# Value products of a graph-attention kernel directly behind a score shot, with their followers half a tile on

## The chip, the cores and the metric

One Trainium2 chip, one of its cores. The metric is the device time of one execution in microseconds; the times are the median of three runs. Engines are named as in the profile: PE is TensorE's matmuls, PEld its weight loads, DVE VectorE, ACT ScalarE, POOL GpSimd, SP the queue that issues most DMAs.

## The reference

For 16 graphs of 1024 nodes with 256 features: a layer norm, attention of 8 heads of 32 features with a 0/1 adjacency mask, the output projection added to x; then a second layer norm, whose result feeds a graph-attention router over a million edges and four experts. Cut to the part that the change touches:

```python
Q, K, V = (proj(Wq, bq), proj(Wk, bk), proj(Wv, bv))        # of layernorm(x), 8 heads of 32
scores = jnp.einsum('bhnd,bhmd->bhnm', Q, K) * SCALE
scores = jnp.where(adj[:, None, :, :] == 0, -jnp.inf, scores)
out = jnp.einsum('bhnm,bhmd->bhnd', softmax(scores), V)
x = x + jnp.einsum('bno,po->bnp', out, Wo) + bo
h = layernorm(x).reshape(M, Dc) @ W_gat                      # M x 16, 4 heads of 4
a_src, a_dst = (h * att_src).sum(-1), (h * att_dst).sum(-1)  # 4 + 4 coefficients per node
```

## The kernel before, in words

All is computed in float32. Five phases follow each other (`build`), and the change is in the first alone, `attention_phase`, which writes x after attention, its transposed second norm and a table of h with the eight coefficients per node. The others sort the edges and sum the messages while experts run on TensorE, and mix the experts.

The attention phase works on 128 **tiles** of 128 query nodes, eight per graph. A tile has eight **units**, one per head: 128 queries against 1024 keys, u = 8T + k in the code, k from 0 to 7. Each engine has one queue, written out by hand as a loop over the tile T and inside it over k (ScalarE, VectorE) or over s from 0 to 3 (TensorE, two units per turn); which work of which tile is done at which k or s is what the order of the work is made of. Semaphores join them.

The path of a pair of units is: a **score shot**, `scores(n)` (L729), four concurrent 32-row matmuls twice, into PSUM banks 0 to 3 for units 2n and 2n + 1; per unit VectorE's `mask_and_maximum` (L473) adds the mask, takes the row maximum and writes to `sc`, of which there are four (`SCR`); ScalarE's `exponential` (L379) is in place; TensorE's `transposed` (L738), eight 128x128 transposes, writes to banks `T0` and `T0 + 1`, and ScalarE's `take_transposed` (L386) copies both banks at once to one of the six `pT` (`PTR`). `transposed(u)` waits for the copy of unit u - 1:

```python
            def transposed(u):
                pe.wait_ge(s_exp, u + 1)
                if u:
                    pe.wait_ge(s_pc, u)
```

Four units later `weighted_values(q)` (L750), the **value products**, multiplies four `pT` with V: 32 matmuls of 32 output rows into bank 6. A score shot n waits until VectorE has read unit 2n - 1.

Around this, once per tile, through bank 6 or bank 7: `first_transposes` (L699) of the normalized x of tile T + 10, copied by ScalarE's `take_xnT` (L359); `project` (L708), one of eight Q and K projections of a graph, copied by `take_projection` (L375); `values` (L715), V of a tile, to VectorE's `take_values` (L462); `reciprocals` (L757), the softmax sums spread by a transpose, used by `scale_output` (L487) on what `take_output` (L393) copied; `output_projection` (L771), to `add_residual` (L494); `second_transposes` (L777), copied by `take_xn2T` (L400); `gat_rows` (L764), to `take_table` (L511), which in a graph's last tile also makes the coefficients (L516, L517). Since there are only two banks for these, each waits for the copy of the one in front of it on its bank.

TensorE's turn at s is the shot of the next pair, `transposed(2n)`, one of these pieces, `transposed(2n + 1)`, and in two turns one piece more. VectorE also has edge work (`edges_within`) in all graphs but those of the "cells" stage; GpSimd then scatters.

Of the kernel before, what the change touches and what calls it, by code (L numbers as in the profile page):

```python
# [5 lines left out]
P = 128  # L6
# [73 lines left out]
def attention_phase(nc, d, B):  # L80

    signals = []
    with ExitStack() as ctx:
# [87 lines left out]
        def _(sp):  # L171
# [70 lines left out]

            for T in range(TILES + 6):
                at = T - EDGE_WORK.index("buckets") * TN
# [17 lines left out]
                if 0 <= j < TILES and j % 4 == 3:  # L262
                    half = j // 4
                    sp.wait_ge(s_xn2T, j + 1)
                    sp.dma_start(d.xnT[half // 2, :, :, half % 2 * 512:half % 2 * 512 + 512], xn2T[:, half % 2, :, :]).then_inc(s_xnTo[half % 2], 16)
                j = T - 5
                if 0 <= j < TILES and j % TN == TN - 1:
# [84 lines left out]
        def _(act):  # L352
# [58 lines left out]
            for T in range(TILES + 4):  # L411
                for k in range(H):
                    u = H * T + k
                    if u < UNITS:
                        exponential(u)
                    if k == 2 and 1 <= T <= TILES:
                        take_output(2 * T - 1)
                    if k == 3 and T + LEAD < TILES:
                        take_xnT(T + LEAD)
                    if k == 4 and T + KQ_LEAD < TILES:  # L420
                        take_projection(T + KQ_LEAD)
                    if k == 6 and T < TILES:
                        take_output(2 * T)
                    if k == 7 and 0 <= T - 3 < TILES:
                        take_xn2T(T - 3)
                    if 1 <= u <= UNITS:
                        take_transposed(u - 1)

        @block.vector
        def _(dve):  # L430
# [75 lines left out]
            def take_table(R):  # L506
                b, t = R // TN, R % TN
                dve.wait_ge(s_h, R + 1)
                if t == 0 and b >= 2:
                    dve.wait_ge(s_tabo[b % 2], 16 * (b // 2))  # L510
                dve.tensor_copy(tab[:, b % 2, t, 0:GC], ps[:, B6, 2 * P:2 * P + GC]).then_inc(s_tab, 1)  # L511
                if t == TN - 1:
                    dve.wait_ge(s_tab, R + 1)
                    mine = tab[:, b % 2, :, :]
                    for n in range(2):
                        link(dve.tensor_tensor(tmp16[:, :, :], mine[:, :, 0:GC], att[:, n, None, :].to_broadcast([P, TN, GC]), ALU.mult))  # L516
                        link(dve.tensor_reduce(mine[:, :, GC + 4 * n:GC + 4 * n + 4], tmp16[:, :, :].rearrange("p t (h e) -> p t h e", h=4),  # L517
                                               AX_X, ALU.add))
                    dve.sem_inc(s_tabs, 1)
# [131 lines left out]
            for j in range(LN_LEAD):  # L651
                first_norm(j)
                first_measure(j + 1)
                if j >= 3 and j - 3 < V_LEAD:
                    take_values(j - 3)
            for T in range(TILES + 5):
                for k in range(H):
                    u = H * T + k
                    if u < UNITS:
                        mask_and_maximum(u)  # L660
                    if k == 1:
                        if 0 <= T - 2 < TILES:
                            add_residual(T - 2)
                        if T >= 1 and T + V_LEAD - 1 < TILES:
                            take_values(T + V_LEAD - 1)
                        if 1 <= T <= TILES:
                            invert(T - 1)
                    if k == 2:
                        if 0 <= T - 3 < TILES:
                            second_norm(T - 3)  # L670
                        if 0 <= T - 2 < TILES:
                            second_measure(T - 2)
                    if k == 4:
                        if T + LN_LEAD < TILES:
                            first_norm(T + LN_LEAD)
                        if T + LN_LEAD + 1 < TILES:
                            first_measure(T + LN_LEAD + 1)
                    if k == 6 and T + 2 < TILES:
                        make_mask(T + 2)
                    if k == 5:  # L680
                        if 1 <= T <= TILES:
                            scale_output(T - 1)
                        if 0 <= T - 4 < TILES:
                            take_table(T - 4)
                    if u < UNITS:
                        edges_within(u // 64, u % 64)
# [5 lines left out]
        def _(pe):  # L692
# [107 lines left out]
            for T in range(TILES + 4):  # L800
                for s in range(4):
                    n = 4 * T + s
                    if n + 1 < SHOTS:
                        scores(n + 1)
                    if n < SHOTS:
                        transposed(2 * n)
                    if s == 0 and 1 <= T <= TILES:
                        pe.wait_ge(s_vt, min(T + V_LEAD - 1 + 1, TILES))
                        weighted_values(2 * T - 1)
                    if s == 1:  # L810
                        if T + KQ_LEAD < TILES:
                            if T + LEAD < TILES:
                                pe.wait_ge(s_xnT, T + LEAD + 1)
                            else:
                                pe.wait_ge(s_x1, T - 1)
                            project(T + KQ_LEAD)
                        if 1 <= T <= TILES:
# [6 lines left out]
                        if 1 <= T <= TILES:  # L824
                            reciprocals(T - 1)
                    if s == 2 and T < TILES:
                        if T >= 1:
                            pe.wait_ge(s_o, T)
                        if T >= 4:
                            pe.wait_ge(s_tab, T - 3)  # L830
                        weighted_values(2 * T)
                    if s == 3:
                        if 1 <= T <= TILES:
                            if T >= 3:
                                pe.wait_ge(s_xn2T, T - 2)
                            else:
                                pe.wait_ge(s_kqc, T + KQ_LEAD + 1)
                            output_projection(T - 1)
                        if T + V_LEAD < TILES:
                            pe.wait_ge(s_oc, 2 * T + 1)  # L840
                            values(T + V_LEAD)
                    if n < SHOTS:
                        transposed(2 * n + 1)
                    if s == 0 and T + LEAD < TILES:
                        if T >= 2:
                            pe.wait_ge(s_x1, T - 1)
                        elif T == 1:
                            pe.wait_ge(s_kqc, T + KQ_LEAD)
                        else:
                            pe.wait_ge(s_xnT, LEAD)  # L850
                        first_transposes(T + LEAD)
                    if s == 2 and 0 <= T - 3 < TILES:
                        pe.wait_ge(s_kqc, min(T + KQ_LEAD + 1, TILES))
                        if T <= TILES + 1:
                            pe.wait_ge(s_x1, T - 1)
                        second_transposes(T - 3)
    nc.clear_and_free_semaphores(signals)
# [1041 lines left out]
```

## Time and profile before

| what | us |
|---|---|
| median of three runs | 5010.98 (5010.02 to 5012.82) |
| the profiled execution, its own time | 5013.61 |
| its span, from first to last instruction | 5011.9 |
| TensorE busy (matmuls) | 4698.1, 94% |
| VectorE busy | 3659.4, 73% |
| ScalarE busy | 2784.8, 56% |
| GpSimd busy | 1991.1, 40% |

The attention phase is some 2880 us of the span. Busy time of TensorE is modelled from its pipeline, and two groups can overlap by some 0.1 us, so lengths of work are best taken from start to start. ScalarE's idle time ahead of the pT copies is put down to TensorE, and VectorE's ahead of the maxima to the score shots.

### The profile page before, as it was taken

The page shows a single profiled execution, that of the slowest core. Times are in us where ns is not written, and L with a number is a line of the kernel's source. Part 1 is how long each engine was busy: PE and PEld are TensorE (multiplying, and loading weights), DVE is VectorE, ACT ScalarE, POOL GpSimd, SP SyncE. Part 2 cuts the span into 40 slices and gives each one's busy share as a digit, 9 for nine tenths or more (in the row PEclk, how much of TensorE's full clock was granted, in tenths as well). Part 3 has the DMA queues.
Part 4 walks back from the last instruction along what each step waited for, and adds up shares of the span by engine and source line. Part 5 has one row for each costly group of instructions (what it writes and reads, how often), then busy time and mean ns, then how long its engine had stood idle before and what let it go on. Part 6 is the DMA issues. An engine that isn't in the chain of part 4 may idle for free. (4 is left out here: it accounts for less than half of the span.)

```text
span 5011.9 us, 105154 instructions
## 1 busy us (share of the span) xinstructions
PE 4698.1 (94%) x41612; PEld 3255.0 (65%) x41612; DVE 3659.4 (73%) x6947; ACT 2784.8 (56%) x4288; POOL 1991.1 (40%) x2479
## 2 busy tenths in 40 slices
PE   6999999999999999999999889999999999949998
PEld 3666666666666666666666656666666666626665
DVE  4988888896666666679998777778777757726555
ACT  3888888888888888888888711111111113112211
POOL 1111111116777777740110067777777752200000
PEclk9999999999999999999999999999999999979999
DMA  2122211111121121212111142222222321082454
GB/s 86 50 63 62 63 53 56 53 45 53 50 55 51 46 53 53 53 47 57 53 45 47 36 101 55 59 55 59 59 55 55 55 40 39 35 92 100 178 206 151
DMA packets 237000, 328.67 MB, mean 66 GB/s; under 512 B 101216, under 2 KB 165984, under 8 KB 233440
## 3 DMA queue, kind: packets, MB, share of 16 engines
q1 hardware_dynamic: 187360, 295.31, 19.8%
q0 software_dynamic: 49152, 26.63, 3.8%
q8 instruction: 334, 5.47, 0.5%
q14 instruction: 154, 1.26, 0.1%
HBM read 201.54 MB, written 103.47 MB: 61 GB/s over the span
## 5 line engine op out<-in xcount | busy, mean ns | idle before, releaser
L473 DVE CUSTOM_DVE_ANT_0 sc<-ps,mb 128x1024 f32<-128x1024 f32 x1024 | 1245.9, 1221 | 530.7 <-PE ps L729 305.3
L386 ACT ACTIVATE pT<-ps 128x1024 f32<-128x1024 f32 x1024 | 1048.4, 1024 | 403.0 <-PE ps L738 371.8
L738 PEld LDWEIGHTS ps<-ident,sc 128*128 128x128 f32 x8192 | 893.7, 141 | 500.4 <-issue 487.0
L925 ACT ACTIVATE x_hid<-x_ps,x_b 128x512 f32<-128x512 f32 x512 | 351.0, 687 | 1487.0 <-PE x_ps L916 1486.9
L379 ACT ACTIVATE sc<-sc,top 128x1024 f32<-128x1024 f32 x1024 | 1168.3, 1141 | 11.0 <-DVE top L473 10.3
L738 PE MATMUL ps<-ident,sc 128*128 128x128 f32 x8192 | 1099.9, 277 | 35.9 <-ACT pT L386 7.0
L1080 POOL DMA_INDIRECT m_G<-tab_scratch,m_arena x768 | 904.7, 1178 | 263.1 <-issue 226.8
L916 PE MATMUL x_ps<-x_xT,x_w 128*128 128x512 f32 x2048 | 925.1, 599 | 75.9 <-PEq L1434 67.8
L934 PE MATMUL x_ps<-x_w,x_hid 128*128 128x256 f32 x4096 | 937.2, 381 | 0.0
L934 PEld LDWEIGHTS x_ps<-x_w,x_hid 128*128 128x128 f32 x4096 | 766.4, 190 | 150.6 <-issue 59.6
L291 POOL TENSOR_SCALAR var<-mv 128x1 f32<-128x1 f32 x256 | 70.1, 274 | 1632.1 <-DVE mv L441 1631.4
L310 POOL DMA_INDIRECT cells_scratch<-skey,sidx x624 | 618.2, 991 | 216.4 <-issue 216.4
L916 PEld LDWEIGHTS x_ps<-x_xT,x_w 128*128 128x128 f32 x2048 | 384.9, 192 | 484.7 <-issue 466.0
L729 PE MATMUL ps<-k,qf 32*128 32x512 f32 x2048 | 578.3, 641 | 50.8 <-DVE top L473 47.6
L729 PE MATMUL ps<-k1s,qd 32*128 32x512 f32 x2048 | 578.3, 641 | 0.0
L750 PE MATMUL ps<-pT,vt 128*32 128x128 f32 x16384 | 500.2, 274 | 1.2 <-ACT pT L386 1.2
L750 PEld LDWEIGHTS ps<-pT,vt 128*32 128x32 f32 x16384 | 431.5, 110 | 44.0 <-issue 44.0
L943 DVE TENSOR_TENSOR x_y<-x_ps,x_b 128x512 f32<-128x512 f32 x184 | 126.7, 689 | 332.8 <-PE x_ps L934 331.3
L1291 DVE TENSOR_TENSOR m_arena<-m_arena 128x3072 bf16<-128x3072 bf16 x192 | 331.4, 1754 | 2.4
L729 PEld LDWEIGHTS ps<-k,qf 32*128 32x128 f32 x2048 | 153.4, 183 | 145.8 <-DVE top L473 91.8
L1276 DVE MAX8 m_arena<-m_arena 128x8 f32<-128x512 f32 x288 | 200.0, 694 | 11.1
L379 ACT ACTIVATION_READ_ACCUMULATOR sc<-sc,top 128x1 f32 x1024 | 195.3, 191 | 0.0
(231 smaller groups left out, 4538.9 us busy)
## 6 DMA issues: line engine op xcount, KB each, us to landing
adjb<-in_adj SPq DMA_DIRECT2D x128, 512.0 KB
early_scratch<-x_y SPq DMA_DIRECT2D x92, 512.0 KB
l_early<-early_scratch SPq DMA_DIRECT2D x23, 2048.0 KB, 8.7
xb<-in_x SPq DMA_DIRECT2D x128, 128.0 KB, 3.7
qd<-qf SPq DMA_DIRECT2D x128, 128.0 KB
x_scratch<-xb SPq DMA_DIRECT2D x128, 128.0 KB
xnT_scratch<-xn2T SPq DMA_DIRECT2D x32, 512.0 KB, 4.6
x_xT<-xnT_scratch SPq DMA_DIRECT2D x32, 512.0 KB, 5.3
```

What stands on the lines that cost most here:

```text
L310: pool.indirect_dma_start(d.cells, bass.IndirectOffsetOnAxis(ap=sidx[:, b, c:c + 1], axis=0), skey[:, b, c:c + 1], None, bounds_check=P * ...
L379: act.activation(sc[:, u % SCR, :], sc[:, u % SCR, :], ACT.Exp, bias=top[:, u % 16:u % 16 + 1], scale=-1.0, accum_out=den[:, u % 16:u % 16 ...
L386: act.activation(pT[:, u % PTR, :], ps[:, T0:T0 + 2, :].rearrange("p b n -> p (b n)"), ACT.Copy).then_inc(s_pc, 1)
L473: dve.tensor_tensor_reduce(out=sc[:, u % SCR, :], in0=ps[:, at:at + 2, :].rearrange("p b n -> p (b n)"), in1=mb[:, T % 4, :], scale=1.0, s ...
L729: last = pe.matmul(ps[:, 2 * a + nh, :], q[at:at + 32, g, t * P:(t + 1) * P], k[at:at + 32, b % 2, g, :], start=True, stop=True)
L738: last = pe.transpose(ps[:, T0 + c // 4, (c % 4) * P:(c % 4 + 1) * P], sc[:, u % SCR, c * P:(c + 1) * P], ident[:, :])
L750: last = pe.matmul(ps[32 * a:32 * a + 32, B6, 0:P], vt[:, b % 2, c, 32 * h:32 * h + 32], pT[:, (4 * q + a) % PTR, c * P:(c + 1) * P], star ...
L916: last = pe.matmul(self.ps[:, f % 2, :], self.w1[:, e, k, f * P:(f + 1) * P], self.xT[:, c % 2, k, :], start=k == 0, stop=k == 1)
L925: act.activation(self.hid[:, n % 2, f, :], self.ps[:, f % 2, :], ACT.Gelu, bias=self.b1[:, n % NE, f:f + 1]).then_inc(self.s_act, 1)
L934: last = pe.matmul(self.ps[:, 2 + t // 2, (t % 2) * D:(t % 2 + 1) * D], self.hid[:, n % 2, f, t * P:(t + 1) * P], self.w2[:, e, f, :], sta ...
L1080: pool.indirect_dma_start(G[:, c, :], None, table, bass.IndirectOffsetOnAxis(ap=idxT[:, c // P, c % P:c % P + 1], axis=0), bounds_check=LA ...
L1291: dve.tensor_tensor(onehot[:, m % 2, :, :, :, :].rearrange("p a g v c -> p (a g) v c"), iota2[:, None, :, :].to_broadcast([P, HC, P, 2]), ...
```

## The change

Nothing is computed otherwise, and each engine issues the same instructions. Their order changes on TensorE, ScalarE, VectorE and SP, and with it some waits. In TensorE's loop the value products go from between `transposed(2n)` and `transposed(2n + 1)` to between a shot and `transposed(2n)`: those of the last four units of the tile before at s == 1, those of the first four at s == 3. `first_transposes` and `second_transposes`, which stood behind `transposed(2n + 1)`, go in front of it. The projections and the other pieces move by one to three turns; `output_projection` and `values` take the place between the transposes at s == 0, `gat_rows`, `reciprocals` and `project` that at s == 2. The copies on ScalarE and VectorE move accordingly. The coefficients, four instructions on VectorE at the end of `take_table`, are a function of their own, called a tile later, one instruction at each of k == 0, 1, 2 and 5; SP stores the table a tile later. The copy of transposed probabilities is the same in both kernels.

TensorE, the first half of a tile in the middle of a graph, before (ps<-ident,sc are the transposes of a unit, ps<-k,qf and ps<-k1s,qd the shot, ps<-pT,vt the value products):

```order
L738 MATMUL ps<-ident,sc 128x128 x8
L750 MATMUL ps<-pT,vt 32x128 x32
L738 MATMUL ps<-ident,sc 128x128 x8
L699 MATMUL ps<-ident,xn 128x128 x2
L729 MATMUL ps<-k,qf 128x512 x2
L729 MATMUL ps<-k1s,qd 128x512 x2
L738 MATMUL ps<-ident,sc 128x128 x8
L708 MATMUL ps<-xnT,wq 128x512 x2
```

The same place now:

```order
L746 MATMUL ps<-ident,sc 128x128 x8
L779 MATMUL ps<-wo,oT 128x256 x2
L723 MATMUL ps<-wv,xnT 128x256 x2
L746 MATMUL ps<-ident,sc 128x128 x8
L737 MATMUL ps<-k,qf 128x512 x2
L737 MATMUL ps<-k1s,qd 128x512 x2
L758 MATMUL ps<-pT,vt 32x128 x32
L746 MATMUL ps<-ident,sc 128x128 x8
L785 MATMUL ps<-ident,xn 128x128 x2
L746 MATMUL ps<-ident,sc 128x128 x8
```

The value products have left the place between two units' transposes for the one behind the shot, and a pair of normalized transposes alone stands between units 2 and 3.

ScalarE, the turns k == 3 and k == 4 of a tile, before (sc,den<-sc,top is the exponential, pT<-ps the copy of a transposed unit):

```order
L379 ACTIVATE sc,den<-sc,top 128x1024
L359 ACTIVATE xnT<-ps 128x2x128
L386 ACTIVATE pT<-ps 128x1024
L379 ACTIVATE sc,den<-sc,top 128x1024
L375 ACTIVATE k<-ps,bqk 128x512
L386 ACTIVATE pT<-ps 128x1024
```

The same turns now:

```order
L379 ACTIVATE sc,den<-sc,top 128x1024
L393 ACTIVATE oT<-ps 128x128
L386 ACTIVATE pT<-ps 128x1024
L379 ACTIVATE sc,den<-sc,top 128x1024
L400 ACTIVATE xn2T<-ps 128x2x128
L386 ACTIVATE pT<-ps 128x1024
```

The copy of the value products now comes in front of unit 2's copy, and the copy of xn2T in front of unit 3's.

The diff, whole but for TensorE's removed lines, which stand in the kernel above:

```diff
--- before.py
+++ after.py
@@ -240,7 +240,7 @@
             for n in range(KQ_LEAD):
                 duplicate(n)
 
-            for T in range(TILES + 6):
+            for T in range(TILES + 7):
                 at = T - EDGE_WORK.index("buckets") * TN
                 if at == 0:
                     load_cells(0)
@@ -263,7 +263,7 @@
                     half = j // 4
                     sp.wait_ge(s_xn2T, j + 1)
                     sp.dma_start(d.xnT[half // 2, :, :, half % 2 * 512:half % 2 * 512 + 512], xn2T[:, half % 2, :, :]).then_inc(s_xnTo[half % 2], 16)
-                j = T - 5
+                j = T - 6
                 if 0 <= j < TILES and j % TN == TN - 1:
                     b = j // TN
                     sp.wait_ge(s_tabs, b + 1)
@@ -413,16 +413,16 @@
                     u = H * T + k
                     if u < UNITS:
                         exponential(u)
-                    if k == 2 and 1 <= T <= TILES:
+                    if k == 0 and 0 <= T - 1 and T - 1 + LEAD < TILES:
+                        take_xnT(T - 1 + LEAD)
+                    if k == 3 and 1 <= T <= TILES:
                         take_output(2 * T - 1)
-                    if k == 3 and T + LEAD < TILES:
-                        take_xnT(T + LEAD)
-                    if k == 4 and T + KQ_LEAD < TILES:
+                    if k == 4 and 0 <= T - 3 < TILES:
+                        take_xn2T(T - 3)
+                    if k == 6 and T + KQ_LEAD < TILES:
                         take_projection(T + KQ_LEAD)
-                    if k == 6 and T < TILES:
+                    if k == 7 and T < TILES:
                         take_output(2 * T)
-                    if k == 7 and 0 <= T - 3 < TILES:
-                        take_xn2T(T - 3)
                     if 1 <= u <= UNITS:
                         take_transposed(u - 1)
 
@@ -509,13 +509,20 @@
                 if t == 0 and b >= 2:
                     dve.wait_ge(s_tabo[b % 2], 16 * (b // 2))
                 dve.tensor_copy(tab[:, b % 2, t, 0:GC], ps[:, B6, 2 * P:2 * P + GC]).then_inc(s_tab, 1)
-                if t == TN - 1:
-                    dve.wait_ge(s_tab, R + 1)
-                    mine = tab[:, b % 2, :, :]
-                    for n in range(2):
-                        link(dve.tensor_tensor(tmp16[:, :, :], mine[:, :, 0:GC], att[:, n, None, :].to_broadcast([P, TN, GC]), ALU.mult))
-                        link(dve.tensor_reduce(mine[:, :, GC + 4 * n:GC + 4 * n + 4], tmp16[:, :, :].rearrange("p t (h e) -> p t h e", h=4),
-                                               AX_X, ALU.add))
+
+            COEFFICIENTS = (0, 1, 2, 5)
+
+            def coefficients(b, step):
+
+                mine, n = tab[:, b % 2, :, :], step // 2
+                if step == 0:
+                    dve.wait_ge(s_tab, TN * (b + 1))
+                if step % 2 == 0:
+                    link(dve.tensor_tensor(tmp16[:, :, :], mine[:, :, 0:GC], att[:, n, None, :].to_broadcast([P, TN, GC]), ALU.mult))
+                else:
+                    link(dve.tensor_reduce(mine[:, :, GC + 4 * n:GC + 4 * n + 4], tmp16[:, :, :].rearrange("p t (h e) -> p t h e", h=4),
+                                           AX_X, ALU.add))
+                if step == 3:
                     dve.sem_inc(s_tabs, 1)
 
             def note_left(step, values):
@@ -653,35 +660,36 @@
                 first_measure(j + 1)
                 if j >= 3 and j - 3 < V_LEAD:
                     take_values(j - 3)
-            for T in range(TILES + 5):
+            for T in range(TILES + 6):
                 for k in range(H):
                     u = H * T + k
                     if u < UNITS:
                         mask_and_maximum(u)
-                    if k == 1:
+                    if k == 1 and 0 <= T - 3 < TILES:
+                        second_norm(T - 3)
+                    if k == 3:
                         if 0 <= T - 2 < TILES:
                             add_residual(T - 2)
                         if T >= 1 and T + V_LEAD - 1 < TILES:
                             take_values(T + V_LEAD - 1)
                         if 1 <= T <= TILES:
                             invert(T - 1)
-                    if k == 2:
-                        if 0 <= T - 3 < TILES:
-                            second_norm(T - 3)
+                    if k == 4:
                         if 0 <= T - 2 < TILES:
                             second_measure(T - 2)
-                    if k == 4:
                         if T + LN_LEAD < TILES:
                             first_norm(T + LN_LEAD)
                         if T + LN_LEAD + 1 < TILES:
                             first_measure(T + LN_LEAD + 1)
                     if k == 6 and T + 2 < TILES:
                         make_mask(T + 2)
-                    if k == 5:
+                    if k == 7:
                         if 1 <= T <= TILES:
                             scale_output(T - 1)
                         if 0 <= T - 4 < TILES:
                             take_table(T - 4)
+                    if k in COEFFICIENTS and 0 <= T - 5 < TILES and (T - 5) % TN == TN - 1:
+                        coefficients((T - 5) // TN, COEFFICIENTS.index(k))
                     if u < UNITS:
                         edges_within(u // 64, u % 64)
             note_left(0, spare[:, SLOTS:N])
@@ -802,18 +810,34 @@
                     n = 4 * T + s
                     if n + 1 < SHOTS:
                         scores(n + 1)
+                    if s == 1 and 1 <= T <= TILES:
+                        pe.wait_ge(s_vt, min(T + V_LEAD, TILES))
+                        weighted_values(2 * T - 1)
+                    if s == 3 and T < TILES:
+                        if T >= 1:
+                            pe.wait_ge(s_o, T)
+                        if T >= 4:
+                            pe.wait_ge(s_tab, T - 3)
+                        weighted_values(2 * T)
                     if n < SHOTS:
                         transposed(2 * n)
...
+                    if s == 0:
+                        if 2 <= T <= TILES + 1:
+                            if T - 1 + LEAD < TILES:
+                                pe.wait_ge(s_xnT, T + LEAD)
                             else:
...
+                                pe.wait_ge(s_kqc, min(T + KQ_LEAD, TILES))
+                                pe.wait_ge(s_xn2T, min(T - 3, TILES))
+                            output_projection(T - 2)
+                        if T >= 1 and T - 1 + V_LEAD < TILES:
+                            pe.wait_ge(s_oc, 2 * T - 1)
+                            values(T - 1 + V_LEAD)
+                    if s == 1 and 0 <= T - 3 < TILES:
+                        pe.wait_ge(s_x1, min(T - 1, TILES))
+                        if T > TILES + 1:
+                            pe.wait_ge(s_xn2T, T - 3)
+                        second_transposes(T - 3)
+                    if s == 2:
                         if 1 <= T <= TILES:
                             pe.wait_ge(s_oc, 2 * T)
                         elif T > TILES:
@@ -823,37 +847,19 @@
                             gat_rows(T - 4)
                         if 1 <= T <= TILES:
                             reciprocals(T - 1)
...
+                        if T + KQ_LEAD < TILES:
                             if T >= 3:
                                 pe.wait_ge(s_xn2T, T - 2)
+                            elif T == 2:
+                                pe.wait_ge(s_x1, 1)
                             else:
...
+                                pe.wait_ge(s_xnT, T + LEAD)
+                            project(T + KQ_LEAD)
+                    if s == 3 and T + LEAD < TILES:
+                        pe.wait_ge(s_kqc, T + KQ_LEAD + 1)
+                        first_transposes(T + LEAD)
                     if n < SHOTS:
                         transposed(2 * n + 1)
...
     nc.clear_and_free_semaphores(signals)
     nc.all_engine_barrier()
 
```

## Rows read from the trace of the kernel before

**Rows 1.** Busy time of each engine behind the attention phase, with TensorE's granted clock:
```profile
core 0: us, PE busy (x) PEld busy (x) DVE busy (x) ACT busy (x) POOL busy (x), PEclk, DMA share, GB/s
2880.00:2890.00 10.00, 0.00 (x0) 0.00 (x0) 0.00 (x0) 0.00 (x0) 0.00 (x0) 0.50 0.11 39
```
**Rows 2.** Timeline, PE, one tile: start, length (us), engine, line, what, idle before:
```profile
1524.67 1.06 PE L738 MATMUL ps<-ident,sc 128*128 128x128 f32 x8
1525.66 1.96 PE L750 MATMUL ps<-pT,vt 128*32 128x128 f32 x64
1527.55 1.09 PE L738 MATMUL ps<-ident,sc 128*128 128x128 f32 x8
1528.48 0.38 PE L699 MATMUL ps<-ident,xn 128*128 128x128 f32 x2
1528.79 0.70 PE L729 MATMUL ps<-k,qf 32*128 32x512 f32 x2
...
1529.86 1.09 PE L738 MATMUL ps<-ident,sc 128*128 128x128 f32 x8
1531.15 1.98 PE L708 MATMUL ps<-xnT,wk 128*128 128x512 f32 x4 [0.20 <-ACT xnT L359]
...
1533.59 1.04 PE L738 MATMUL ps<-ident,sc 128*128 128x128 f32 x8
1534.56 0.70 PE L729 MATMUL ps<-k,qf 32*128 32x512 f32 x2
...
1535.83 1.06 PE L738 MATMUL ps<-ident,sc 128*128 128x128 f32 x8
...
1541.02 1.09 PE L738 MATMUL ps<-ident,sc 128*128 128x128 f32 x8
1542.32 1.13 PE L771 MATMUL ps<-wo,oT 128*128 128x256 f32 x4 [0.20 <-ACT xn2T L400]
1543.29 1.03 PE L715 MATMUL ps<-wv,xnT 128*128 128x256 f32 x4
1544.15 1.04 PE L738 MATMUL ps<-ident,sc 128*128 128x128 f32 x8
...
1546.39 1.07 PE L738 MATMUL ps<-ident,sc 128*128 128x128 f32 x8
```
**Rows 3.** Timeline, ACT, two copies of transposed units and what lies between:
```profile
1528.68 1.02 ACT L386 ACTIVATE pT<-ps 128x1024 f32<-128x1024 f32 x1 [0.59 <-PE ps L738]
1529.60 1.14 ACT L379 ACTIVATE sc<-sc,top 128x1024 f32<-128x1024 f32 x1
...
1530.73 0.37 ACT L359 ACTIVATE xnT<-ps 128x256 f32<-128x256 f32 x1
1530.99 1.02 ACT L386 ACTIVATE pT<-ps 128x1024 f32<-128x1024 f32 x1
```
**Rows 4.** Timeline, PE, the last tiles of the attention phase:
```profile
2812.86 1.09 PE L738 MATMUL ps<-ident,sc 128*128 128x128 f32 x8
...
2815.16 1.07 PE L738 MATMUL ps<-ident,sc 128*128 128x128 f32 x8 [0.59 <-ACT pT L386]
...
2859.56 1.09 PE L738 MATMUL ps<-ident,sc 128*128 128x128 f32 x8
2860.48 0.38 PE L777 MATMUL ps<-ident,xn 128*128 128x128 f32 x2
2861.85 1.06 PE L738 MATMUL ps<-ident,sc 128*128 128x128 f32 x8 [0.99 <-ACT pT L386]
...
2864.17 1.07 PE L738 MATMUL ps<-ident,sc 128*128 128x128 f32 x8
```
**Rows 5.** L386 in two stretches: stretch, busy time (count), granted clock, DMA, GB/s:
```profile
130.00:2670.00 2540.00, 950.06 (x928) 1.00 0.19 53
2735.00:2855.00 120.00, 49.15 (x48) 1.00 0.11 34
```
**Rows 6.** Page, costliest groups: count, busy, mean ns, idle before and its releaser:
```profile
L473 DVE CUSTOM_DVE_ANT_0 sc<-ps,mb 128x1024 f32<-128x1024 f32 x1024 | 1245.9, 1221 | 530.7 <-PE ps L729 305.3
...
L729 PE MATMUL ps<-k,qf 32*128 32x512 f32 x2048 | 578.3, 641 | 50.8 <-DVE top L473 47.6
```
**Rows 7.** Timeline, PE, transposes early in the run, the clock at its lower level:
```profile
81.29 1.97 PE L738 MATMUL ps<-ident,sc 128*128 128x128 f32 x8
```

More of the change, by code:

```diff
@@ L804, in _ @@
                         scores(n + 1)
+                    if s == 1 and 1 <= T <= TILES:
[7 more added lines that the diff above has]
+                        weighted_values(2 * T)
                     if n < SHOTS:
                         transposed(2 * n)
[L807 to L813, printed above, removed]
-                            else:
-                                pe.wait_ge(s_x1, T - 1)
-                            project(T + KQ_LEAD)
+                    if s == 0:
+                        if 2 <= T <= TILES + 1:
+                            if T - 1 + LEAD < TILES:
+                                pe.wait_ge(s_xnT, T + LEAD)
+                            else:
+                                pe.wait_ge(s_kqc, min(T + KQ_LEAD, TILES))
[10 more added lines that the diff above has]
+                    if s == 2:
                         if 1 <= T <= TILES:
@@ L825, in _ @@
                             reciprocals(T - 1)
[L826 to L833, printed above, removed]
+                        if T + KQ_LEAD < TILES:
                             if T >= 3:
                                 pe.wait_ge(s_xn2T, T - 2)
-                            else:
[L837 to L841, printed above, removed]
+                            elif T == 2:
+                                pe.wait_ge(s_x1, 1)
+                            else:
+                                pe.wait_ge(s_xnT, T + LEAD)
[3 more added lines that the diff above has]
+                        first_transposes(T + LEAD)
                     if n < SHOTS:
                         transposed(2 * n + 1)
[L844 to L856, printed above, removed]
     nc.clear_and_free_semaphores(signals)
```

## The prediction

> **What bounds the kernel now.** I read the page first, then the bands of 2.5 to 20 us of the instruction timeline, and last the waits. The page gives TensorE 94% of the span, in the table above; that is a share, not yet a reason. The attention phase ends before 2880 us, where no engine has work [rows 1], and the change touches nothing behind that. So the whole question is the length of one query tile, 128 times.
>
> The timeline of one tile of TensorE [rows 2] answers it. I name the eight transposes of a unit (L738) T0 to T7 by the unit's number in its tile, and measure from start to start. The tile runs from T0 at 1524.67 to the next T0 at 1546.39: 21.72 us. Reading its gaps: a transpose group that was not held up takes 0.93 (1527.55 to 1528.48), 0.97 ahead of a score shot (1533.59 to 1534.56), 0.99 after a wait (1524.67 to 1525.66); a score shot 1.07 (1528.79 to 1529.86); value products 1.89 (1525.66 to 1527.55); transposes of a normalized tile 0.31.
>
> Where a score shot is all that lies between two transposes, as between T3 and T4, the pitch is 2.24 (1533.59 to 1535.83) and not 0.97 + 1.07 = 2.04. What ends that wait is the copy out of PSUM: both PSUM banks of a transposed unit are used by every unit, so T4 waits until ScalarE has copied unit 3. The copy takes 1.02 us [rows 3]; it starts 1.13 behind its transposes (1527.55 to 1528.68). Behind a copy ScalarE is free again after 0.92, an exponential holds it 1.13 (1529.60 to 1530.73), a small copy 0.26 (to 1530.99), so a copy, an exponential and a small copy together make 2.31. TensorE waits too in front of L708 and L771: T2 to L708 is 1.29 where 0.93 would do, with xnT as the releaser, and the same before L771 with xn2T [rows 2].
>
> The tile in sum, before: T0 to T1 2.88, T1 to T2 2.31, T2 to T3 3.73, T3 to T4 2.24, and the second half 2.88, 2.31, 3.13, 2.24. That is 21.72.
>
> **The change, part by part.** Removed from both halves of a tile: the value products between a unit's transposes and the next (T0 to T1, T4 to T5), and the two waits for a fresh xnT or xn2T, 0.36 each, because those copies now lie a transposed unit ahead of who reads them. Added: value products behind the shots that start the second and fourth quarter, where a shot alone already covers most of a copy. What took their cover elsewhere is worked through pair by pair.
>
> T0 to T1 now holds L771 and L715: 0.99, then twice 0.86 (1543.29 to 1544.15; L771 has the same size), 2.71. T1 to T2 holds a shot and value products: 0.97 + 1.07 + 1.89 = 3.93. T2 to T3 holds only 0.31 of other work, so the work would be 1.24, but the copy has to be finished. This very sequence stands in the last tile of the trace of before, where no score shots are left: value products, T at 2859.56, L777, and the next T at 2861.85 with 0.99 idle whose releaser is pT L386 [rows 4]. The pitch is 2.29. In a tile nearer to steady state L764 and L757 alone stand between, and the pitch is 2.30 (2812.86 to 2815.16). So I take 2.29. T3 to T4 is a shot again, but ScalarE now also has the xn2T copy in that turn (k == 4): 2.32 by the same rows (2861.85 to 2864.17). T4 to T5 has L764, L757 and L708: 0.99 plus 2.44 (1531.15 to 1533.59), 3.43. T5 to T6 is 3.93 again; T6 to T7 has L699 alone, 2.29; T7 to the next T0 has a shot, with the xnT copy in ScalarE's turn, 2.32.
>
> Sum: 2.71 + 3.93 + 2.29 + 2.32 + 3.43 + 3.93 + 2.29 + 2.32 = 23.22 us, against 21.72: **+1.50 us per tile**. In words: two stalls of 1.05 open (2.29 less 0.93 and 0.31), the two of 0.21 behind T3 and T7 grow by 0.08, and two of 0.36 close.
>
> The one unknown price is a shot directly followed by value products, which the trace lacks. Low end: 0.53, if the products could start with the shot's second pair of matmuls. High end: 1.28, a shot plus the 0.21 that stands behind shots now. I take 1.07, since transposes too are products over all 128 rows, and start no earlier behind a shot. The ends are worth -1.08 and +0.42 per tile, -138 and +54 us.
>
> Count of tiles: 118 of the full kind, 118 x 1.50 = 177. The last ten lose L699, then L715, then L708, but the pitch of 2.29 stays: without L699 T6 to T7 is still 2.29 where nothing was lost to it before. The last six come to 2.29 + 3.93 + 2.29 + 2.32 + 2.30 + 3.93 + 2.29 + 2.32 = 21.67, and take some 20 now (48 copies in 120 us, [rows 5]), +1.7; the four before them about the same: 10 x 1.7 = 17. Together 194.
>
> Slips: 928 copies, 116 tiles, in 2540 us [rows 5] are 20 us more than 116 x 21.72. They are tiles in which a shot waited for VectorE, 47.6 us in total over the run [rows 6]. VectorE has more idle time in a longer tile, so some go: I take -8 (ends 0 and -20).
>
> Edits at nothing: coefficients in four steps (the same four instructions per image, on VectorE, which sits idle 530.7 us ahead of its maxima [rows 6]; if VectorE were the bound they would cost the same as before). Moved VectorE turns: add_residual and take_values at k == 3 are done before the value products ask for vt, which now comes a shot and a quarter tile later; scale_output at k == 7 has a shot's 1.07 of cover plus the time TensorE takes to reach it. If that cover is gone, value products wait for 0.4 to 0.8 each. SP's table store comes one turn later and nothing waits for it but the end of the phase, where the steps for the last image add at most a microsecond. The number of DMAs and of instructions stays. "Copied whole" changes nothing: one 128x1024 copy per unit is there already [rows 3].
>
> Total: +186. The profiled execution took 5013.6 us, so 5199.6; the median of the runs lies 2.6 below it, and so the forecast is **5197 us**.
>
> What new idle time does to TensorE's clock: the granted clock is 1.00 in the steady stretch and also in the last tiles [rows 5], where transposes, an idle time of 0.59 and transposes stand together [rows 4]. So the sum holds no term for it. The Trainium skill ("TensorE: Matmul & The Clock Gate", section "A second HAM failure mode: psum-queue depth-cycling") says that short idle times between groups of matmuls, made by cycling through PSUM banks, can let the clock swing between its levels; by that rule the new tile would be one of those, and the time that of the third rival below.
>
> **The rivals.** *VectorE sets some shots.* In the images with edge work on VectorE, k == 4 now carries three pieces besides its maximum (the second measure, the first norm, the first measure). For it: shots waited for VectorE 47.6 us already [rows 6]. Against: the quarter with k == 4 is the longest one (shot, value products, T, L777, T). Were the waits to double, +48 and no slips saved: 5253. Chance 0.13.
>
> *Part of the new stalls is absorbed* because the waits of neighbours chain otherwise than summed: half of the 1.50, near 5105. Against it stands that the pitches are read from the same sequences. Chance 0.08.
>
> *The clock falls* in the stretch T2 to T4, which is nearly all transposes. At the level of 1.2 GHz eight transposes took 1.97 [rows 7] against 1.09. Six groups per tile are 5.3 us, 676 over all: near 5870. Against: 1.00 in the last tiles. Chance 0.03.
>
> *Value products overlap the shot in front of them*: the other side. For it: the weight loads of transposes are seen to wait while a shot runs, so the engine might use this time better with narrow weights. It decides from 0.75 us per place on (half of 1.50); if a whole shot of 1.07 were hidden, twice a tile, the tile would be 21.08, and the total 2.14 x 128 = 274 below the forecast: 4923. Against: no group in the trace starts before a shot's second pair is through. Chance 0.05, of it 0.01 within 0.2%. That the change does as good as nothing, its two sides cancelling: 0.01.
>
> **How the numbers follow.** Forecast 0.70. Slower than now hold the forecast and three rivals, 0.94; within 0.2% 0.02; faster 0.04. Differences below 0.2% can hardly be told from none here. The range goes from 5155 (all slips saved, 12 more than taken, and value products 0.12 us earlier behind each shot, 31) to 5250 (the high end of the shot's price, or VectorE's waits doubled). It leaves out the clock, the overlap and most of the absorbed case, some 0.15 to 0.2.
>
> **What would show it.** Tile pitch 23.2 in the middle of attention; idle near 1.0 ahead of the second of two transposes around L777 and around L699 (785 and 707 in the changed file), released by pT; no idle ahead of the projections; ScalarE's share lower; granted clock 1.00; everything behind attention as long as now. The forecast is wrong if the pitch is under 22.7 or over 23.7, or if score shots wait for VectorE over 100 us.

## The result, and the profile after

The changed kernel takes 5171.42 us (median of four runs, 5169.31 to 5173.76) against 5011.58 (median of four as well): ratio 1.032, 95% interval 1.0307 to 1.0333, 160 us more. The forecast was 5197.

The page of the changed kernel, busy time and its costliest groups that answer to [rows 6] (L737 is the score shot, L746 the transposes; count, then busy, mean ns, and idle before with its releaser):

```profile
PE 4654.5 (90%) x41612; PEld 3245.4 (63%) x41612; DVE 3654.2 (71%) x6947; ACT 2807.1 (54%) x4288; POOL 1990.0 (38%) x2479
...
L473 DVE CUSTOM_DVE_ANT_0 sc<-ps,mb 128x1024 f32<-128x1024 f32 x1024 | 1245.0, 1222 | 733.7 <-PE ps L737 400.6
L386 ACT ACTIVATE pT<-ps 128x1024 f32<-128x1024 f32 x1024 | 1047.4, 1023 | 305.0 <-PE ps L746 275.0
...
L746 PE MATMUL ps<-ident,sc 128*128 128x128 f32 x8192 | 1094.3, 277 | 303.1 <-ACT pT L386 301.0
...
L737 PE MATMUL ps<-k,qf 32*128 32x512 f32 x2048 | 578.5, 641 | 23.3 <-DVE top L473 23.3
```

The transposes' line in the page of the kernel before:

```profile
L738 PE MATMUL ps<-ident,sc 128*128 128x128 f32 x8192 | 1099.9, 277 | 35.9 <-ACT pT L386 7.0
```

The work is the same, to the count. What is new is the line of L746: TensorE's transposes now have 303 us of idle time in front of them, 301 of it until a copy of pT ends, where it was 35.9 in all. VectorE idles more, not less, and score shots wait 23.3 us for it, where it was 47.6.

The timeline of one tile of TensorE in the changed kernel, from the T0 at 1606.39 to behind the T5 at 1620.80 (start, length):

```profile
1606.39 1.06 PE L746 MATMUL ps<-ident,sc 128*128 128x128 f32 x8 [0.18 <-ACT pT L386]
1607.30 1.03 PE L779 MATMUL ps<-wo,oT 128*128 128x256 f32 x4
1608.16 1.03 PE L723 MATMUL ps<-wv,xnT 128*128 128x256 f32 x4
1609.03 1.04 PE L746 MATMUL ps<-ident,sc 128*128 128x128 f32 x8
1609.99 0.70 PE L737 MATMUL ps<-k,qf 32*128 32x512 f32 x2
...
1611.06 1.96 PE L758 MATMUL ps<-pT,vt 128*32 128x128 f32 x64
1612.95 1.09 PE L746 MATMUL ps<-ident,sc 128*128 128x128 f32 x8
1613.88 0.38 PE L785 MATMUL ps<-ident,xn 128*128 128x128 f32 x2
1615.24 1.07 PE L746 MATMUL ps<-ident,sc 128*128 128x128 f32 x8 [0.99 <-ACT pT L386]
1616.24 0.70 PE L737 MATMUL ps<-k,qf 32*128 32x512 f32 x2
...
1617.56 1.06 PE L746 MATMUL ps<-ident,sc 128*128 128x128 f32 x8 [0.18 <-ACT pT L386]
1618.46 0.52 PE L772 MATMUL ps<-wgat,xn2T 128*128 128x16 f32 x4
1618.83 0.41 PE L765 MATMUL ps<-ident,rec 128*128 128x128 f32 x2
1619.08 1.88 PE L716 MATMUL ps<-xnT,wk 128*128 128x512 f32 x4
1620.80 1.04 PE L746 MATMUL ps<-ident,sc 128*128 128x128 f32 x8
```

Read from start to start: T0 to T1 2.64, T1 to T2 3.92, T2 to T3 2.29, T3 to T4 2.32, T4 to T5 3.24. The two pitches at whose end TensorE waits for a copy, 2.29 and 2.32, are the ones of [rows 4] to the hundredth, the first with the same 0.99 of idle time. The second half of the tile shows the last three pitches again (3.92, 2.30, 2.31), so the tile is 2.64 + 3.24 + 2 x (3.92 + 2.29 + 2.32) = 22.94 us, against 21.72. TensorE waits for xnT and xn2T no more: L716 and L779 start without a wait. Value products start 1.07 behind their score shot, when it is through.

How many copies fit into the steady stretch and into the last tiles, with the granted clock, for [rows 5]:

```profile
130.00:2820.00 2690.00, 954.63 (x934) 1.00 0.18 51
2890.00:3010.00 120.00, 45.02 (x44) 1.00 0.09 26
```

934 copies are 116.75 tiles; at 22.94 they would take 2678 us, so 12 us are slips, where 20 were before; a count of copies is good to one copy, here 2.9 us. The clock is 1.00 in both stretches: two idle times of 0.99 us and two of 0.18 in every tile did not lower it. Behind the attention phase there is a stretch without any matmul; it held 2880 to 2890 before [rows 1], and now 3036 to 3048:

```profile
3036.00:3048.00 12.00, 0.00 (x0) 0.00 (x0) 0.73 (x3) 0.00 (x0) 0.00 (x0) 0.50 0.15 41
```

The last matmul ahead of it starts at 2875.35 before and at 3033.48 now. So 158 of the 160 us have come into being ahead of it.

### The profile page after: what moved, and what is told of

It is laid out like the page before. It is cut to its first block and busy times, and to the rows that moved or that the text cites. A ratio compares the mean times of both kernels' runs of the same rounds, so it can differ in the third digit from the quotient of the medians.

```text
span 5172.0 us, 105167 instructions
## 1 busy us (share of the span) xinstructions
PE 4654.5 (90%) x41612; PEld 3245.4 (63%) x41612; DVE 3654.2 (71%) x6947; ACT 2807.1 (54%) x4288; POOL 1990.0 (38%) x2479
## 5 line engine op out<-in xcount | busy, mean ns | idle before, releaser
L746 PE MATMUL ps<-ident,sc 128*128 128x128 f32 x8192 | 1094.3, 277 | 303.1 <-ACT pT L386 301.0
L746 PEld LDWEIGHTS ps<-ident,sc 128*128 128x128 f32 x8192 | 898.6, 141 | 693.5 <-issue 680.4
L386 ACT ACTIVATE pT<-ps 128x1024 f32<-128x1024 f32 x1024 | 1047.4, 1023 | 305.0 <-PE ps L746 275.0
L737 PE MATMUL ps<-k,qf 32*128 32x512 f32 x2048 | 578.5, 641 | 23.3 <-DVE top L473 23.3
L737 PE MATMUL ps<-k1s,qd 32*128 32x512 f32 x2048 | 578.6, 641 | 0.0
L737 PEld LDWEIGHTS ps<-k,qf 32*128 32x128 f32 x2048 | 153.4, 183 | 113.7 <-issue 68.8
```

The source lines that it names most:

```text
L386: act.activation(pT[:, u % PTR, :], ps[:, T0:T0 + 2, :].rearrange("p b n -> p (b n)"), ACT.Copy).then_inc(s_pc, 1)
L737: last = pe.matmul(ps[:, 2 * a + nh, :], q[at:at + 32, g, t * P:(t + 1) * P], k[at:at + 32, b % 2, g, :], start=True, stop=True)
L746: last = pe.transpose(ps[:, T0 + c // 4, (c % 4) * P:(c % 4 + 1) * P], sc[:, u % SCR, c * P:(c + 1) * P], ident[:, :])
```

## The experiments

The theory: T3 and T7 stand behind a whole copy with 0.3 us of other work in front of them, and this is what the change costs. The rivals: the moves on VectorE or ScalarE cost (the coefficients and the buffers among them), or TensorE's work itself sets the pace. The kernel before took 5004.7 to 5006.5 us (medians) beside these runs; ratios are to it. "Before" and "after" below are the two kernels as they are, and each diff is against the one that is named.

**e2, more work in the new gaps (after).** The pair of transposes is issued four times over, in `first_transposes` and `second_transposes`:

```diff
-                for c in range(2):
+                for c in (0, 1, 0, 1, 0, 1, 0, 1):
```

> The changed kernel with every pair of transposes of a normalized tile issued four times over (the same result written again): 6 more transposes, 0.72 us, in each of the two places that hold nothing else. If TensorE idles 1.0 us there for the copy of a unit, the work fits into the idle time and costs nothing: 5165 to 5185. If TensorE's own work set the pace, or the wait were for VectorE further on, 2 x 0.72 x 118 = +170: near 5340.

Measured 5163.99, ratio 1.0313 (1.0296 to 1.0331): the ratio of the changed kernel itself, with some 160 us of added TensorE work: by so much falls the idle time ahead of the transposes, from 303.1 to 144.0. The timeline of e2 shows where it went; the idle time shrank from 0.99 to 0.33, and the pitch from T2 to T3 stayed (1611.96 to 1614.26, 2.30, where it was 2.29):

```profile
1611.96 1.09 PE L746 MATMUL ps<-ident,sc 128*128 128x128 f32 x8
1612.89 1.04 PE L785 MATMUL ps<-ident,xn 128*128 128x128 f32 x8
1614.26 1.06 PE L746 MATMUL ps<-ident,sc 128*128 128x128 f32 x8 [0.33 <-ACT pT L386]
```

So the gap is idle time until the copy ends, and not work.

**e3, the same edit in the kernel before.**

> The kernel before with the same 6 more transposes in each pair. There the pair stands together with a score shot between two units' transposes, where the work (2.31) is already longer than the copy's turnaround (2.29), so nothing hides them: +1.42 us per tile, near 5180. If the idle time in TensorE were spread evenly and absorbed it as in the changed kernel, near 5011.

Measured 5058.29, ratio 1.0106 (1.009 to 1.0123): +52 us, between the two. The expectation forgot a wait of the same tile. The timeline of e3, T1, T2, the first two matmuls of the projection behind it, and T3:

```profile
1617.44 1.09 PE L738 MATMUL ps<-ident,sc 128*128 128x128 f32 x8
...
1620.41 1.09 PE L738 MATMUL ps<-ident,sc 128*128 128x128 f32 x8
1621.34 1.02 PE L708 MATMUL ps<-xnT,wq 128*128 128x512 f32 x2
...
1623.67 1.04 PE L738 MATMUL ps<-ident,sc 128*128 128x128 f32 x8
```

T1 to T2 is 2.97 where it was 2.31, 0.66 more. But L708 now starts 0.93 behind T2, with no wait, where it was 1.29 [rows 2], and T2 to T3 is 3.26 where it was 3.73: 0.47 comes back. That leaves 0.19 per pair, 0.38 per tile if the second half is alike, some 45 of the 52 us. The added work is not hidden behind the copy of pT, as in e2, but it takes the place of the next wait.

**e1, the two waits alone (before).** In ScalarE's loop the small copies go ahead of the turn's exponential:

```diff
+                    if k == 3 and T + LEAD < TILES:
+                        take_xnT(T + LEAD)
+                    if k == 7 and 0 <= T - 3 < TILES:
+                        take_xn2T(T - 3)
                     if u < UNITS:
                         exponential(u)
```

> The kernel before with one thing changed on ScalarE: the copy of xnT is issued ahead of the exponential of its turn (k == 3) and not behind it, and that of xn2T likewise (k == 7). If the two waits of 0.36 us per tile that the change closed are worth what the sum gave them, this alone closes them: 2 x 0.36 x 118 tiles = 85 us less, some of it given back to score shots that wait for VectorE, so 4925 to 4945 us. If those waits were covered by something else that ends last (VectorE's maxima, ScalarE itself), within 15 us of 5011.

Measured 4966.63, ratio 0.992 (0.9904 to 0.9937): -40 us, less than expected. The copies of pT in two stretches, one with edge work on VectorE and one without, in e1, and the same in the kernel before:

```profile
300.00:900.00 600.00, 230.57 (x226) 1.00 0.20 59
1300.00:1800.00 500.00, 195.42 (x191) 1.00 0.19 52
```
```profile
300.00:900.00 600.00, 225.25 (x220) 1.00 0.20 58
1300.00:1800.00 500.00, 188.33 (x184) 1.00 0.19 52
```

Without edge work the tile goes from 21.7 to 500 x 8 / 191 = 20.9 us, more than the two waits of 0.36; the timeline in the last section has 0.47 for the first. With edge work it goes only from 21.8 to 21.2: there score shots wait longer for VectorE. Over the run these waits are 87.0 us, where 47.6 were [rows 6]; e1's page:

```profile
L729 PE MATMUL ps<-k,qf 32*128 32x512 f32 x2048 | 579.3, 642 | 91.5 <-DVE top L473 87.0
```

One of them alone is 10.71 us long: VectorE stands still until GpSimd's scatter is through, as in e8 (last section). So the waits are real, and worth some 0.9 per tile, where nothing else is late.

**e4, a shorter copy (after).** ScalarE copies only the first 512 of the 1024 columns of a unit; the rest of pT is set to zero once, so half of the probabilities are left out.

```diff
-                act.activation(pT[:, u % PTR, :], ps[:, T0:T0 + 2, :].rearrange("p b n -> p (b n)"), ACT.Copy).then_inc(s_pc, 1)
+                act.activation(pT[:, u % PTR, 0:512], ps[:, T0, :], ACT.Copy).then_inc(s_pc, 1)
```

> The changed kernel with ScalarE copying only the first half (128x512) of each transposed unit, the other half of pT set to zero once: half of the probabilities are left out of the value products. The copy gets some 0.34 us shorter (0.69 against 1.02), TensorE's work stays. If the copy's turnaround sets the pitch from T2 to T4 and from T6 to T0, each goes from 4.61 to about 3.93: -1.36 per tile, -160 us, near 5010. If the new order costs because of VectorE's turns, the copy's length would matter little: above 5100.

Measured 5048.97, ratio 1.0088 (1.0071 to 1.0105): 115 us less than e2. The timeline of e4 around T2 and T3:

```profile
1607.10 1.09 PE L747 MATMUL ps<-ident,sc 128*128 128x128 f32 x8
1608.03 0.38 PE L708 MATMUL ps<-ident,xn 128*128 128x128 f32 x2
1608.97 1.06 PE L747 MATMUL ps<-ident,sc 128*128 128x128 f32 x8 [0.56 <-ACT pT L387]
...
1611.04 1.09 PE L747 MATMUL ps<-ident,sc 128*128 128x128 f32 x8
```

The pitch is 1.87 and no more 2.29, by the 0.42 that the copy got shorter (0.60 against 1.02), and T2 to T4 is 3.94, where 3.93 was expected. The direction and the steady pitch are as expected; some 40 us lack. About as much is the growth of the score shots' waits for VectorE, 63.4 where the changed kernel has 23.3; e4's page:

```profile
L738 PE MATMUL ps<-k,qf 32*128 32x512 f32 x2048 | 578.1, 641 | 64.7 <-DVE top L474 63.4
```

**e5, the value products back into the gap (after).** They go behind `transposed(2n)` at s == 1 and s == 3, beside the pair of transposes; `PTR` is 8 and not 6, and the two `take_output` come one turn later.

```diff
-        SCR, PTR = 4, 6
+        SCR, PTR = 4, 8
...
+                    if n < SHOTS:
+                        transposed(2 * n)
                     if s == 1 and 1 <= T <= TILES:
                         pe.wait_ge(s_vt, min(T + V_LEAD, TILES))
                         weighted_values(2 * T - 1)
...
-                    if n < SHOTS:
-                        transposed(2 * n)
```

> The changed kernel with the value products taken back to the place between two units' transposes (T2 to T3 and T6 to T7, beside the transposes of a normalized tile), two more pT buffers so that no copy has to wait for them, and their copies oT one turn later on ScalarE. All other moves of the change stay. If the change costs because these two places hold too little work to cover a copy, they now hold 2.2 us of it: pitch by the starts seen so far 2.64 + 2.24 + 3.19 + 2.24 + 3.24 + 2.24 + 3.19 + 2.24 = 21.22 in tiles without slips, some given back to VectorE: 4945 to 4985. If the moves on VectorE or ScalarE cost, above 5100.

Measured 4989.1, ratio 0.997 (0.9959 to 0.9982), 4 us above the range's end. All the other moves of the change are still in it, and it is 177 us faster than e6, faster even than the kernel before. The timeline of e5, T2, value products, the pair:

```profile
1608.67 1.06 PE L746 MATMUL ps<-ident,sc 128*128 128x128 f32 x8
1609.67 1.95 PE L758 MATMUL ps<-pT,vt 128*32 128x128 f32 x64
1611.55 0.44 PE L785 MATMUL ps<-ident,xn 128*128 128x128 f32 x2
```

**e6, its two additional buffers alone (after)**, `PTR = 8`.

> The changed kernel with eight pT buffers instead of six and nothing else. No wait for a free pT is seen in its trace: 5160 to 5180, within 0.2% of the changed kernel. If the buffers held ScalarE back, less than 5150.

Measured 5165.71, ratio 1.0324 (1.0306 to 1.0341): nothing. So e5's gain is the place of the value products, with the two `take_output` that go with them; those moves were not run by themselves.

**e7, the coefficients undone (after).**

```diff
+                if t == TN - 1:
+                    for step in range(4):
+                        coefficients(b, step)
...
-                    if k in COEFFICIENTS and 0 <= T - 5 < TILES and (T - 5) % TN == TN - 1:
-                        coefficients((T - 5) // TN, COEFFICIENTS.index(k))
```

> The changed kernel with the four instructions of the coefficients back at the end of the table's last copy. They are 16 of 128 tiles' worth of VectorE work, 1.2 us each time, in a turn behind a maximum while VectorE idles several us per tile: within 0.2% of the changed kernel, 5160 to 5180. If it matters where they stand, up to 16 x 1.2 = 19 us more.

Measured 5164.21, ratio 1.0319 (1.0302 to 1.0337): nothing, as expected.

**e9, copy by halves (after).** Each of a unit's two PSUM banks is copied when its four transposes are through, and the next unit's transposes wait for the bank they write:

```diff
                 for c in range(TN):
+                    if u and c % 4 == 0:
+                        pe.wait_ge(s_pc, 2 * u - 1 + c // 4)
...
+                    if c % 4 == 3:
+                        last.then_inc(s_pt, 1)
...
+                for h in range(2):
+                    act.wait_ge(s_pt, 2 * u + h + 1)
...
+                    act.activation(pT[:, u % PTR, 512 * h:512 * h + 512], ps[:, T0 + h, :], ACT.Copy).then_inc(s_pc, 1)
```

> The changed kernel with each transposed unit copied in two halves, one per PSUM bank, each as soon as its four transposes are through, and the next unit's transposes waiting for the bank they write. Same result, same data copied. If the wait for the whole copy is what T3 and T7 stand in, T2 to T4 and T6 to T0 fall from 4.61 to some 3.8 us each, -1.7 per tile, of which VectorE takes some back: 4975 to 5035. If the price of the change lay elsewhere, ScalarE's 1024 additional instructions would make it the same or slower: 5160 or more.

Measured 4999.1, ratio 0.9985 (0.9975 to 0.9994). The order of the work is the changed kernel's throughout, and its whole loss is gone. The timeline of e9, T2 to T4:

```profile
1607.69 1.09 PE L747 MATMUL ps<-ident,sc 128*128 128x128 f32 x8
1608.62 0.38 PE L708 MATMUL ps<-ident,xn 128*128 128x128 f32 x2
1609.12 1.06 PE L747 MATMUL ps<-ident,sc 128*128 128x128 f32 x8
1610.12 0.70 PE L738 MATMUL ps<-k,qf 32*128 32x512 f32 x2
...
1611.50 1.06 PE L747 MATMUL ps<-ident,sc 128*128 128x128 f32 x8 [0.24 <-ACT pT L387]
```

T2 to T4 takes 3.81 us in place of 4.61. This does not say that the order of before gains nothing by the halves: they were not run on that kernel alone, but on e8 they gain 34 us (e10), where they gain some 170 here.

**e11, e8 and e10, towards a better kernel (before).** In e11 VectorE's additional pieces, edge work too, move behind the second maximum of a pair (odd k); e8 is e11 with e1's early copies; e10 is e8 with e9's halves.

```diff
-                    if k == 4:
-                        if T + LN_LEAD < TILES:
-                            first_norm(T + LN_LEAD)
...
-                    if u < UNITS:
-                        edges_within(u // 64, u % 64)
+                    if u < UNITS and u % 2:
+                        edges_within(u // 64, u % 64 - 1)
+                        edges_within(u // 64, u % 64)
```

> The kernel before with only VectorE's extra pieces in odd turns. Its tiles have 0.36 us twice in which TensorE waits for ScalarE, and only 20 us of slips behind VectorE, so no more than those can go: 4985 to 5000. If the order on VectorE by itself held every tile back, near e8: 4910.

Measured 4994.72, ratio 0.9979 (0.9969 to 0.9988).

> The kernel before with the early small copies of e1, and on VectorE every extra piece, edge work too, moved into odd turns, behind the second maximum of a pair, where the next score shot runs and no shot waits for it unless the pieces are longer than some 1.3 us. e1's tiles without edge work took 20.79, those with it 21.3 to 22. If VectorE's order is what held those back, most of them come to 20.8 to 21.1 and the time to 4895 to 4935. If it is VectorE's amount of work, about e1: 4955 to 4975.

Measured 4906.73, ratio 0.9803 (0.9787 to 0.982). Alone, e11 gives 11 us and e1 40; together they give 98. VectorE's order becomes a limit once ScalarE's is none: score shots wait for VectorE 87.0 us in e1 and 26.2 in e8, in both with the one wait of some 11. The copies of e8 in the stretch with edge work, to be held against e1's 226:

```profile
300.00:900.00 600.00, 234.45 (x230) 1.00 0.20 61
```

> e8 with the same copy by halves. There a wait for the copy is left only behind a lone score shot, 0.2 us in two places: -0.4 per tile, 4855 to 4900. If ScalarE, busy with one more instruction per unit, sets the pace: 4910 or more.

Measured 4873.09, ratio 0.974 (0.9724 to 0.9756), 2.6% below the kernel before: the fastest one here.

## Why the prediction was right, and where it was off

**The mechanism.** A copy of a whole unit must end before the next unit's transposes, and the change leaves two places per tile with 0.31 us of work to cover it. This is shown: adding some 0.66 us of work there costs nothing (e2), giving the value products back takes the loss away (e5), shortening the copy shortens the pitch by as much (e4), and letting it start by halves takes the loss away with the new order in place (e9).

**The new pitches.** 2.29 and 2.32 came out as read from the last tile of before. The unknown price, a shot directly followed by value products, is 1.07 as taken, and neither end of its range.

**The term that was mis-sized** is the work between T0 and T1 and between T4 and T5: 2.71 and 3.43 were forecast, 2.64 and 3.24 measured. I priced L708 with what follows from its row behind a wait (1.83 to the next group; it takes 1.72 here, 1619.08 to 1620.80) and T0 and T4 with the 0.99 that value products followed, where they take 0.91 and 0.90 ahead of other groups. That makes 23.22 against 22.94: 0.28 x 118 = 33 us too many, more than the 26 by which the forecast lies above the measured time. The range held it; its sign was never near in doubt.

**Slips** fell by some 8 us, as taken; the count behind it is good to 3. **The last tiles**: 120 x 8 / 44 = 21.8 us, forecast 21.67.

**The edits at nothing.** The coefficients in four steps were nothing (e7). The moved turns of VectorE and the later table store have no run of their own; e5 and e9 keep them all and lose nothing, so together they cost little. The VectorE rival is refuted in the changed kernel, where shots wait 23.3 us for it and not 47.6. It is right about another kernel: once the waits for ScalarE are closed in the order of before, VectorE is next (e1).

**The clock.** The granted clock stayed 1.00, the upper level, with idle times of 0.99 and 0.18 us between groups, and the rival near 5870 did not come. The Trainium skill ("TensorE: Matmul & The Clock Gate", section "A second HAM failure mode: psum-queue depth-cycling") says that frequent short idle times between groups of matmuls can let the clock swing between its levels; this trace does not show it.

**The absorbed case** did not come: neighbouring waits add up here just as summed. It did come for e3, where I had summed without it.

## What to carry to other kernels

Where a buffer is single, write down for each pair of its uses how much other work stands between them and compare it with the turnaround (here 2.29 us: transposes, hand-over, copy, hand-over). Work that is moved to a gap which is covered already covers nothing there, and is missing where it was taken from; here that cost 1.22 us per tile, what the two closed waits gave already taken off. A release in halves, each as soon as it is done, makes the order matter less: the changed order is 160 us slower than the kernel before as long as a unit is copied whole, and 7 us faster than it once it is copied by halves. Small waits come in chains: the gain of closing one shows in full only once the next engine is not late either (11 and 40 us alone, 98 together).

## What the runs showed of the hardware that was not expected

A wait can cost more than its idle time. Closing the wait for xnT, shown as 0.20 on TensorE and 0.36 by the starts, shortened the way from T2 to T3 in e1 from 3.73 to 3.26 (the second value from the two starts below), since the way from L708 to T3 fell too, from 2.44 to 2.33:

```profile
1602.12 1.09 PE L738 MATMUL ps<-ident,sc 128*128 128x128 f32 x8
1603.05 1.88 PE L708 MATMUL ps<-xnT,wks 128*128 128x512 f32 x4
...
1605.38 1.04 PE L738 MATMUL ps<-ident,sc 128*128 128x128 f32 x8
```

It is not so behind every wait: in the changed kernel T4, after a wait for pT, is followed in 0.90, and T2, without one, in 0.93. Why the projection is slower behind its wait stays open.

A long idle time does lower the clock. In e8 the faster tiles bring VectorE to its bucket search before GpSimd's scatter, which it needs, is through, and TensorE stands for 10.83 us. Behind it the granted clock is 0.50, the lower level, from 2130 to 2133, and 1.00 again from 2136 on; the first transposes take 1.97 and not 1.09 (the first row is VectorE's wait for GpSimd's last word on the scatter, the others TensorE):

```profile
2122.69 0.09 DVE L614 MEMSET kept<- 128x40 f32 x1 [8.87 <-POOL a_dummy L347]
```
```profile
2130.03 1.22 PE L729 MATMUL ps<-k,qf 32*128 32x512 f32 x2 [10.83 <-DVE top L473]
...
2132.05 1.97 PE L738 MATMUL ps<-ident,sc 128*128 128x128 f32 x8
```
